# An LSTM's recurrent matmuls read 32 columns instead of 8 or 16, and the cast and the subtraction of a gate's share stand in two steps

## The chip, the cores and the metric

One NeuronCore of a Trainium2 chip runs the whole program. The metric is device time in microseconds, the median of the runs. Besides these there is one execution recorded by the hardware profiler; every duration below is from it.

## What is computed

The input `x` has 8 sequences of 512 tokens with 256 features. A gated mixture of experts is computed on it, an attention on that, and the result is added to `x`. Then comes the part that this document is about: an LSTM over the 512 tokens, followed by a routed feed-forward on its hidden states, again added.

```python
xW = jnp.einsum('ntd,dg->ntg', x, Wx) + b            # 4 gates of 256

def step(carry, xw_t):
    prev_h, prev_c = carry
    a = xw_t + prev_h @ Wh
    i = sigmoid(a[:, :Hdim]);          f = sigmoid(a[:, Hdim:2*Hdim])
    o = sigmoid(a[:, 2*Hdim:3*Hdim]);  g = tanh(a[:, 3*Hdim:])
    next_c = f * prev_c + i * g
    next_h = o * jnp.tanh(next_c)
    return (next_h, next_c), next_h

# then, on the hidden states hs of all steps:
idx = argmax(softmax(hs @ router_w + router_b)); gate = its probability
out = gate * (hs @ expert_w[idx] + expert_b[idx])     # 8 experts of 256x256
```

## The kernel before

Three stages follow each other: the mixture (`mixture`), the attention (`attention`) and the recurrence (`recurrence`, lines 1148 to 1583). The change touches the recurrence and one line of the mixture's POOL program, which prepares tiles for the recurrence (`small_things`, line 353).

**Layout.** A step handles 8 batch rows (`B` = 8). The 1024 gate columns are 8 groups (`GC`) of 128, which lie on the partitions; the batch lies on the free axis. Group order is f (2 groups), g and i (4), o (2). Every float32 value is held as two float16 parts, high and low. `hs` is a ring of 32 slots (`RING`) with the hidden states: 128 partitions, 2 halves of the features (`KD`), high or low part, 32 x 8 columns. `whh` and `whl` are the high and the low part of the recurrent weights.

**One step on TensorE (PE), lines 1341 to 1359.** The gates accumulate in three PSUM banks, `f_ps`, `gi_ps`, `o_ps`. A gate group takes 16 adjacent columns: 8 that sum the high hidden part's products, 8 for the low part's. `put_share` (line 1268) opens the sum: a matmul with the identity copies the token's own share from `now`, 16 columns per group. `low_products` (line 1251) adds `whl` times the high hidden part, 8 columns; `high_products` (line 1259) adds `whh` times both parts, 16 columns. With 2 feature halves a step has 16 matmuls of the first kind and 16 of the second, and 3 put_share matmuls. Order in PE's queue: put f, put g and i, (hidden state's high part ready) low f, low gi, (low part ready) high f, high gi, then put, low and high of o, then `side`, the side work of this step.

**The rest of a step.** DVE sums the two column sets of a bank into `pre_f`, `pre_gi`, `pre_o`, columns of the same bank (line 1546, three reductions), ACT takes the sigmoids, DVE multiplies f with the cell (L1550) and runs the scan that updates the cell (L1553), ACT takes tanh (L1413), and DVE writes the hidden state: high part (L1557), full (L1559), low part (L1561).

**Blocks of 16 steps.** The 512 steps are 32 blocks (`SUBS`) of 16 (`SB`). Within a block PE's `side` does, per step i: the routing of the previous block (i = 0 and 1), its expert matmuls of 512 columns (`expert_pair`, two in most steps, one in every fourth), and from i = 3 to i = 14 four matmuls of 128 columns of the *next* block's share `x @ Wx` (`share_term`, L1287, six matmuls for each of 8 gate groups c; number n stands in step 3 + n // 4). Before the first of them PE waits for `xs_done`, the two float16 parts of the next block's input. In the last block there is no next share.

**POOL's jobs (lines 1437 to 1465).** At the head of each of its steps POOL waits until the low part of this step's hidden state is written (`lo_ready`, line 1464). It then copies or splits the next block's input (i = 0: `xt`, i = 1: `xs_h`, i = 2: `xs_l`, L1456) or, for gate group c in the step where ACT has copied its share out of PSUM (c = 0 to 7: i = 4, 5, 7, 8, 10, 11, 13, 14), casts it to float16 (L1441) and subtracts to get the low part (L1443), both into `now`. PE waits at i = 0 for all 8 groups of its block (`now_done`, line 1344). ACT may overwrite a share buffer (two, used in turn) when the group two before is done (line 1383).

Semaphores order everything; nothing is planned by a scheduler, each engine runs its program in the order written.

Of the kernel before, what the change touches and what calls it, by code (L numbers as in the profile page):

```python
# [9 lines left out]
ALU = mybir.AluOpType  # L10
# [3 lines left out]
P = 128  # L14
B, L, D = 8, 512, 256
KD = D // P
# [173 lines left out]
def mixture(nc, xT, w1, w2, biases, gating_inputs, context, ahead, later):  # L190
# [10 lines left out]
    with ExitStack() as ctx:  # L201
        s = Scope(nc, ctx)
# [8 lines left out]
        g = s.sb("gelu", [P, GELUS, L])  # L211
# [126 lines left out]
        def _(pool):  # L338
# [8 lines left out]
            def then(ins):  # L347

                steps_done[0] += 1
                ins.then_inc(prepared, 1)  # L350
                pool.wait_ge(prepared, steps_done[0])

            def small_things():
                pool.wait_ge(later_in, 16 * len(later.loads))
                then(pool.tensor_scalar(later.gbias[:, :], later.gbias[:, :], UP, None, ALU.mult))
                then(pool.tensor_scalar(later.gbias[:, 2:4], later.gbias[:, 2:4], 2.0, None, ALU.mult))
                then(pool.tensor_scalar(later.rraw[:, :, :], later.rraw[:, :, :], UP, None, ALU.mult))
                then(pool.tensor_copy(later.wrh[:, :, :], later.rraw[:, :, :]))
                then(pool.tensor_tensor(later.wrl[:, :, :], later.rraw[:, :, :], later.wrh[:, :, :], ALU.subtract))
                then(pool.tensor_copy(later.ident16[:, :], later.ident[:, :]))  # L360
                then(pool.memset(later.ones2[:, :], 1.0))
                last = slice((RING - 1) * B, RING * B)
                then(pool.tensor_copy(later.hs[:, :, 0, last], later.h0[:, :, :]))
                then(pool.tensor_tensor(later.hs[:, :, 1, last], later.h0[:, :, :], later.hs[:, :, 0, last],
                                        ALU.subtract))
                then(pool.memset(later.steps3[:, :, :], 0.0))
                then(pool.memset(later.halves_of_one(), -0.5))
                then(pool.memset(later.ones_between(), 1.0))
                then(pool.memset(later.cells[:, 1, :], 0.0))
# [728 lines left out]
GC = GATES * D // P  # L1098
# [9 lines left out]
CHUNK = 512  # L1108
STORES = 24
GATE_STEPS = 11  # L1110
HALF = D // 2


# [34 lines left out]
def recurrence(nc, ahead, x1, out):  # L1148
# [16 lines left out]
    with ExitStack() as ctx:  # L1165
        s = Scope(nc, ctx)
        wxh, wxl, whh, whl, wrh, wrl = ahead.wxh, ahead.wxl, ahead.whh, ahead.whl, ahead.wrh, ahead.wrl
        gbias, rbias, count, ident, ident16, ones2 = (
            ahead.gbias, ahead.rbias, ahead.count, ahead.ident, ahead.ident16, ahead.ones2)
        hs, steps3, cells = ahead.hs, ahead.steps3, ahead.cells  # L1170
# [3 lines left out]
        share = s.sb("share", [P, 2, SB * B])  # L1174
# [24 lines left out]
        pool_seen = s.sem("pool_seen")  # L1199
        block = ctx.enter_context(nc.Block())  # L1200

        pre_f, pre_gi, pre_o = f_ps[:, 64:64 + 2 * B], gi_ps[:, 64:64 + 4 * B], o_ps[:, 64:64 + 2 * B]
        addends, factors = steps3[:, :, 0:TRIPLE], steps3[:, :, TRIPLE:2 * TRIPLE]

        def third(a, n):
# [19 lines left out]
        def share_step(n):  # L1225

            return 3 + n // 4

        def x_of(sub):

            return x1[:, :, :, bass.ds(SB * sub, SB)].rearrange("p k b t -> p k t b")
# [18 lines left out]
        def _(pe):  # L1250
            def low_products(bank, slot, g0, g1):

                for g in range(g0, g1):
                    for k in range(KD):
                        pe.matmul(bank[:, (g - g0) * 2 * B:(g - g0) * 2 * B + B], whl[:, k, g * P:(g + 1) * P],  # L1255
                                  hs[:, k, 0, slot * B:(slot + 1) * B], start=False, stop=False,
                                  skip_group_check=True)

            def high_products(bank, slot, g0, g1):

                for g in range(g0, g1):
                    for k in range(KD):
                        mm = pe.matmul(bank[:, (g - g0) * 2 * B:(g - g0 + 1) * 2 * B], whh[:, k, g * P:(g + 1) * P],  # L1263
                                       hs[:, k, :, slot * B:(slot + 1) * B], start=False, stop=True,
                                       skip_group_check=True)
                return mm

            def put_share(par, i, bank, a, z):

                pe.matmul(bank[:, 0:(z - a) * 2 * B], ident16[:, :],  # L1270
                          now[:, par, i, a:z, :].rearrange("p g n -> p (g n)"), start=True, stop=False,
                          skip_group_check=True)

            def share_term(sub, n):

                c, n = divmod(n, 6)
                bank = share_ps[c % 2]
                if n == 0:
                    if isinstance(sub, int) and sub == 0:
                        if c > 1:  # L1280
                            pe.wait_ge(now_done, c - 1)
                    else:
                        pe.wait_ge(share_done, GC * (sub - 1) + c + 1)
                    if c == 0:
                        pe.wait_ge(xs_done, sub + 1)
                w, x, k = [(w, x, k) for w, x in ((wxh, xs_h), (wxh, xs_l), (wxl, xs_h)) for k in range(KD)][n]
                mm = pe.matmul(bank[:, 0:SB * B], w[:, k, P * c:P * (c + 1)],  # L1287
                               x[:, k, :, :].rearrange("p t b -> p (t b)"), start=(n == 0), stop=(n == 5))
                if n == 5:
                    mm.then_inc(share_full, 1)  # L1290
# [139 lines left out]
        @block.gpsimd  # L1430
        def _(pool):
            def when(sem, value):

                pool.wait_ge(sem, value)
                pool.nop().then_inc(pool_seen, 1)

            def split_share(sub, c, par):

                when(share_done, GC * (sub - 1) + c + 3)
                src = share[:, c % 2, :].rearrange("p (t b) -> p t b", b=B)  # L1440
                pool.tensor_copy(now[:, par, :, c, 0:B], src).then_inc(now_hi_done, 1)  # L1441
                when(now_hi_done, GC * sub + c + 1)
                pool.tensor_tensor(now[:, par, :, c, B:2 * B], src, now[:, par, :, c, 0:B], ALU.subtract  # L1443
                                   ).then_inc(now_done, 1)

            def jobs(sub, par, i, routing, sharing):
                m = sub - 1
                if routing and i == 0:
                    if not (isinstance(m, int) and m == 0):
                        when(xt_full, m)  # L1450
                    pool.tensor_copy(xt[:, :, :, :], x_of(m)).then_inc(xt_done, 1)
                if sharing and i == 1:
                    pool.tensor_copy(xs_h[:, :, :, :], x_of(sub + 1)).then_inc(xs_hi_done, 1)
                if sharing and i == 2:
                    when(xs_hi_done, sub + 2)
                    pool.tensor_tensor(xs_l[:, :, :, :], x_of(sub + 1), xs_h[:, :, :, :], ALU.subtract  # L1456
                                       ).then_inc(xs_done, 1)
                if sharing:
                    for c in range(GC):
                        if share_step(6 * c + 5) == i:  # L1460
                            split_share(sub + 1, c, 1 - par)

            def step(sub, par, i, routing, sharing):
                when(lo_ready, SB * sub + i + 2)
                jobs(sub, par, i, routing, sharing)

            def body(u, first=False, last=False):
                for par in range(2):
                    for i in range(SB):
                        step(2 * u + par, par, i, not (first and par == 0), not (last and par == 1))  # L1470

            pool.nop().then_inc(hi_ready, 1)
            pool.nop().then_inc(lo_ready, 1)
            turns(pool, body)
            jobs(SUBS, 0, 0, True, False)

        @block.vector
        def _(dve):
# [61 lines left out]
            def step(sub, par, i, routing, adding):  # L1540
                T, p, slot = SB * sub + i, i % 2, SB * par + i
                for bank, n, pre, full, added in ((f_ps, 2, pre_f, f_full, f_added),
                                                  (gi_ps, 4, pre_gi, gi_full, gi_added),
                                                  (o_ps, 2, pre_o, o_full, o_added)):
                    dve.wait_ge(full, T + 1)
                    dve.tensor_reduce(pre.rearrange("p (g b) -> p g b", b=B),  # L1546
                                      bank[:, 0:n * 2 * B].rearrange("p (g s b) -> p g b s", g=n, s=2),
                                      AX.X, ALU.add).then_inc(added, 1)
                dve.wait_ge(f_done, T + 2)
                dve.tensor_tensor(third(addends[:, p, :], 2), f[:, p, :], cell_of(1 - p), ALU.mult  # L1550
# [17 lines left out]
                        step(2 * u + par, par, i, not (first and par == 0), not first)  # L1568

            dve.wait_ge(xs_hi_done, 1)  # L1570
            dve.tensor_tensor(xs_l[:, :, :, :], x_of(0), xs_h[:, :, :, :], ALU.subtract).then_inc(xs_done, 1)
            for c in range(GC):
                dve.wait_ge(now_hi_done, c + 1)
                dve.scalar_tensor_tensor(out=now[:, 0, :, c, B:2 * B],
# [138 lines left out]
```

## Time and profile before

| | us |
|---|---|
| median of 3 runs | 2887.79 |
| lowest, highest | 2885.98, 2890.15 |
| profiled execution's own time | 2890.27 |
| its span, first to last instruction | 2888.2 |

| engine | busy us | share of the span |
|---|---|---|
| PE (matmul) | 2716.6 | 94% |
| PEld (weight load) | 2180.1 | 75% |
| DVE | 2069.4 | 72% |
| ACT | 1428.5 | 49% |
| POOL | 669.5 | 23% |

Matmuls are pipelined and the ends of their records are modelled, so starts say more than durations, and a busy PE is not PE at its peak. "Granted clock" is TensorE's clock as a share of 2.4 GHz; it has two levels, 0.5 and 1. A row of a timeline has the start, the duration, the engine, the line in the kernel, the operation, output and inputs, shapes and the count of merged instructions; in brackets stands how long the engine had been idle and what ended it. Rows of different engines overlap.

### The profile page before, as it was taken

To read this page: it belongs to the slowest core of one execution; us is meant where nothing else is said; L and a number is where in the kernel's file an instruction comes from. 1 tells how busy PE (TensorE), PEld (TensorE's weight loads), DVE (VectorE), ACT (ScalarE), POOL (GpSimd) and SP (SyncE) were. 2 spreads that over 40 slices of the span, in tenths; PEclk is the share of its full clock that TensorE was granted. 3 is DMA by queue.
4 is the path that set the end of the run, shared out by engine and by line. 5 is a ranking of instruction groups with operands and counts; after the bars stand their busy time and mean duration, and the time that the engine had idled before them with its cause. 6 is when DMAs were issued, how large, how long until landed. Compare 5 with 4: busy or idle time off the path is not lost. (4 is left out here: it accounts for less than half of the span.)

```text
span 2888.2 us, 79531 instructions
## 1 busy us (share of the span) xinstructions
PE 2716.6 (94%) x29014; PEld 2180.1 (75%) x29014; DVE 2069.4 (72%) x7112; ACT 1428.5 (49%) x4214; POOL 669.5 (23%) x981
## 2 busy tenths in 40 slices
PE   3899999979999999999999979999999999999998
PEld 3788888858888888888888866666666666666665
DVE  7667667747666766766676657777777777777777
ACT  2455545535555555555555544444444444444443
POOL 2022224412222222222222212222222222222220
PEclk7999999989999999999999975665655655565656
DMA  3433344236554654555465520000000000000000
GB/s 126 139 134 125 134 136 151 91 138 195 166 184 160 199 176 158 196 163 185 158 198 175 178 78 4 6 6 6 7 6 6 6 7 6 6 7 6 6 6 7
DMA packets 130721, 277.51 MB, mean 96 GB/s; under 512 B 18118, under 2 KB 47046, under 8 KB 124328
## 3 DMA queue, kind: packets, MB, share of 16 engines
q1 hardware_dynamic: 123848, 252.66, 27.0%
q0 software_dynamic: 3584, 14.70, 1.3%
q10 hardware_dynamic: 3008, 6.39, 0.6%
q8 instruction: 179, 2.93, 0.4%
q14 instruction: 102, 0.84, 0.1%
HBM read 175.12 MB, written 98.57 MB: 95 GB/s over the span
## 5 line engine op out<-in xcount | busy, mean ns | idle before, releaser
L972 POOL TENSOR_TENSOR prob<-prob,rinv 128x512 f32<-128x512 f32 x256 | 259.9, 1042 | 829.3 <-DVE rinv L1018 827.7
L1406 ACT ACTIVATE forget<-f_ps 128x16 f32<-128x16 f32 x512 | 94.3, 184 | 445.0 <-DVE f_ps L1546 444.9
L1322 PE MATMUL ffn_ps<-weh,hs 128*128 128x512 f16 x512 | 273.3, 588 | 0.0
L908 ACT ACTIVATE prob<-prob,nmax 128x512 f32<-128x512 f32 x256 | 184.4, 721 | 164.2 <-DVE nmax L1010 164.2
L1441 POOL CAST now<-share 128x128 f16<-128x128 f32 x248 | 72.2, 291 | 629.1 <-ACT share L1384 411.3
L1025 DVE COPY dist<-dist_ps 128x320 f32<-128x320 f32 x256 | 124.9, 488 | 121.5 <-PE dist_ps L728 121.5
L1255 PE MATMUL f_ps<-hs,whl 128*128 128x8 f16 x2048 | 136.9, 173 | 75.1 <-DVE hs L1557 72.7
L1557 DVE TENSOR_TENSOR hs<-out_gate,tc 128x16 f16<-128x16 f32 x512 | 89.8, 175 | 132.9 <-ACT tc L1413 131.8
L1263 PE MATMUL gi_ps<-hs,whh 128*128 128x16 f16 x4096 | 182.7, 173 | 0.0
L1255 PE MATMUL gi_ps<-hs,whl 128*128 128x8 f16 x4096 | 179.8, 167 | 0.0
L1255 PEld LDWEIGHTS f_ps<-hs,whl 128*128 128x128 f16 x2048 | 97.3, 106 | 108.5 <-DVE hs L1557 103.0
L1534 DVE SCALAR_TENSOR_TENSOR acc<-ffn_ps,pick,acc 128x128 f32<-128x128 f32 x512 | 173.8, 342 | 4.4 <-PE ffn_ps L1322 4.4
L1413 ACT ACTIVATE tc<-cells 128x16 f32<-128x16 f32 x512 | 114.2, 223 | 126.3 <-DVE cells L1553 126.3
L461 DVE TENSOR_TENSOR h_lo<-gelu,h_hi 128x512 fp32r<-128x512 f32 x192 | 140.1, 769 | 49.1 <-ACT h_hi L322 48.9
L1010 DVE CUSTOM_DVE_ANT_0 prob<-bank,prob 128x512 f32<-128x512 f32 x256 | 170.0, 685 | 1.7 <-PE bank L728 0.5
L916 ACT COPY dist<-dist_ps 128x320 f32<-128x320 f32 x256 | 108.8, 425 | 114.0 <-PE dist_ps L728 110.8
L728 PE MATMUL bank<-part,wh 128*128 128x512 f32 x512 | 164.7, 403 | 0.1
L728 PE MATMUL dist_ps<-rel_h,qp_h 128*128 128x320 f32 x512 | 161.2, 315 | 1.8 <-DVE qp_l L999 1.5
L1546 DVE TENSOR_REDUCE f_ps<-f_ps 128x16 f32<-128x32 f32 x512 | 102.3, 200 | 84.1 <-PE f_ps L1263 54.9
L728 PE MATMUL dist_ps<-rel_l,qp_h 128*128 128x320 f32 x512 | 159.5, 312 | 0.0
L728 PE MATMUL dist_ps<-rel_h,qp_l 128*128 128x320 f32 x512 | 159.4, 311 | 0.0
L992 DVE TENSOR_TENSOR pt_l<-bank,pt_h 128x512 fp32r<-128x512 f32 x256 | 158.5, 681 | 0.5 <-ACT pt_h L893 0.5
(229 smaller groups left out, 8486.7 us busy)
## 6 DMA issues: line engine op xcount, KB each, us to landing
skew<-dist SPq DMA_DIRECT2D x256, 320.0 KB, 2.8
prob<-skew SPq DMA_DIRECT2D x256, 256.0 KB, 2.9
raw<-in_w_dram SPq DMA_DIRECT2D x48, 1024.0 KB, 5.3
part<-context SPq DMA_DIRECT2D x34, 1024.0 KB, 5.1
context<-split POOLq DMA_DIRECT2D x8, 1024.0 KB, 5.1
x_raw<-in_xT_dram SPq DMA_DIRECT2D x8, 512.0 KB, 5.9
x<-in_xT_dram ACTq DMA_DIRECT2D x4, 1024.0 KB, 9.5
raw_w<-in_wqkvo_dram SPq DMA_DIRECT2D x4, 1024.0 KB, 6.4
```

Of the source, the lines that this page charges most:

```text
L461: dve.tensor_tensor(h_lo[:, oc, :], g[:, oc % GELUS, :], h_hi[:, oc, :].bitcast(F32), ALU.subtract).then_inc(lo_done, 1)
L728: mm = pe.matmul(out, a, x, start=start and i == 0, stop=stop and i == len(terms) - 1)
L908: act.activation(prob[:, i, :], prob[:, i, :], ACT.Exp, scale=-1.0, bias=nmax[:, i:i + 1], accum_out=total[:, i:i + 1]).then_inc(exp_done, 1)
L972: pool.tensor_tensor(prob[:, i, :], prob[:, i, :], rinv[:, i:i + 1].to_broadcast([P, L]), ALU.mult).then_inc(prob_done, 1)
L992: dve.tensor_tensor(lo, view(banks[BANK[name]][:, :]), hi.bitcast(F32), ALU.subtract).then_inc(freed, 1)
L1010: dve.tensor_tensor_reduce(out=prob[:, i, :], in0=banks[BANK[f"s{slot}.{q}"]][:, :], in1=prob[:, i, :], scale=-1.0, scalar=3.0e38, op0=ALU ...
L1025: dve.tensor_copy(dist[:, q, HALF_WIN:WIN], dist_ps[1][:, 0:HALF_WIN]).then_inc(dist_right, 1)
L1255: pe.matmul(bank[:, (g - g0) * 2 * B:(g - g0) * 2 * B + B], whl[:, k, g * P:(g + 1) * P], hs[:, k, 0, slot * B:(slot + 1) * B], start=Fals ...
L1263: mm = pe.matmul(bank[:, (g - g0) * 2 * B:(g - g0 + 1) * 2 * B], whh[:, k, g * P:(g + 1) * P], hs[:, k, :, slot * B:(slot + 1) * B], start ...
L1322: mm = pe.matmul(bank[:, :], hidden(par, part, k), w[:, k, cols], start=False, stop=(n == 6))
L1413: act.activation(tc[:, p, :], cell_of(p), ACT.Tanh, scale=2.0).then_inc(tanh_done, 1)
L1534: dve.scalar_tensor_tensor(out=acc[:, buf, cols], in0=ffn_ps[n // 4 % 2][:, (e % 2) * D + HALF * half: (e % 2) * D + HALF * (half + 1)], s ...
```

## The change

- **Columns of a recurrent matmul.** `low_products` reads 4 ring slots, 32 columns, ending with the one that is wanted (the first slots of the ring: beginning at slot 0), and `high_products` reads two slots with both parts, 32 columns. The other slots' products fall on columns beside the group's own that nobody reads. A group therefore takes 72 columns (`SPAN`): its own high columns at 24, its low columns 32 later. put_share, the reductions and `pre_*` follow that layout through `gate_columns`; put_share writes 16 columns per group as before.
- **`hs` is cleared** by POOL in `small_things`, since slots are read that no step has written yet.
- **POOL's pieces.** `split_share` is parted: `share_high` (cast) stays in its step, `share_low` (subtraction) comes one step later, ahead of a cast that stands there. The subtraction into `xs_l` is cut into two feature halves, in steps 2 and 3. `xs_done` now counts halves; PE still waits for it ahead of its first share matmul of the next block, in step 3, and for `now_done` at step 0.

```diff
@@ small_things, mixture's POOL program
+                then(pool.memset(later.hs[:, :, :, :], 0.0))
@@ constants
+OWN, SPAN, APART = 3 * B, 9 * B, 4 * B
@@ recurrence
-        pre_f, pre_gi, pre_o = f_ps[:, 64:64 + 2 * B], gi_ps[:, 64:64 + 4 * B], o_ps[:, 64:64 + 2 * B]
+        pre_f, pre_gi, pre_o = f_ps[:, 384:384 + 2 * B], gi_ps[:, 384:384 + 4 * B], o_ps[:, 384:384 + 2 * B]
+
+        def gate_columns(bank, n):
+
+            own = bank[:, OWN:OWN + SPAN * n].rearrange("p (g x) -> p g x", g=n)[:, :, 0:2 * APART]
+            return own.rearrange("p g (s x) -> p g s x", s=2)[:, :, :, 0:B]
@@ TensorE
             def low_products(bank, slot, g0, g1):
+                first = max(slot - 3, 0)
                 for g in range(g0, g1):
+                    at = OWN + SPAN * (g - g0) - B * (slot - first)
                     for k in range(KD):
-                        pe.matmul(bank[:, (g - g0) * 2 * B:(g - g0) * 2 * B + B], whl[:, k, g * P:(g + 1) * P],
-                                  hs[:, k, 0, slot * B:(slot + 1) * B], start=False, stop=False,
+                        pe.matmul(bank[:, at:at + 4 * B], whl[:, k, g * P:(g + 1) * P],
+                                  hs[:, k, 0, first * B:(first + 4) * B], start=False, stop=False,
                                   skip_group_check=True)
             def high_products(bank, slot, g0, g1):
+                first = slot - slot % 2
                 for g in range(g0, g1):
+                    at = OWN + SPAN * (g - g0) - B * (slot - first)
+                    out = bank[:, at:at + 2 * APART].rearrange("p (s n) -> p s n", s=2)[:, :, 0:2 * B]
                     for k in range(KD):
-                        mm = pe.matmul(bank[:, (g - g0) * 2 * B:(g - g0 + 1) * 2 * B], whh[:, k, g * P:(g + 1) * P],
-                                       hs[:, k, :, slot * B:(slot + 1) * B], start=False, stop=True,
-                                       skip_group_check=True)
+                        mm = pe.matmul(out, whh[:, k, g * P:(g + 1) * P], hs[:, k, :, first * B:(first + 2) * B],
+                                       start=False, stop=True, skip_group_check=True)
             def put_share(par, i, bank, a, z):
-                pe.matmul(bank[:, 0:(z - a) * 2 * B], ident16[:, :],
-                          now[:, par, i, a:z, :].rearrange("p g n -> p (g n)"), start=True, stop=False,
+                pe.matmul(gate_columns(bank, z - a), ident16[:, :],
+                          now[:, par, i, a:z, :].rearrange("p g (s b) -> p g s b", s=2), start=True, stop=False,
                           skip_group_check=True)
@@ share_term
                     if c == 0:
-                        pe.wait_ge(xs_done, sub + 1)
+                        pe.wait_ge(xs_done, KD * sub + KD)
@@ POOL
-            def split_share(sub, c, par):
+            def share_high(sub, c, par):
                 when(share_done, GC * (sub - 1) + c + 3)
...
+            def share_low(sub, c, par):
+
                 when(now_hi_done, GC * sub + c + 1)
...
             def jobs(sub, par, i, routing, sharing):
                 m = sub - 1
+                if sharing:
+                    for c in range(GC):
+                        if share_step(6 * c + 5) + 1 == i:
+                            share_low(sub + 1, c, 1 - par)
...
-                if sharing and i == 2:
+                if sharing and i in (2, 3):
+                    k = i - 2
                     when(xs_hi_done, sub + 2)
-                    pool.tensor_tensor(xs_l[:, :, :, :], x_of(sub + 1), xs_h[:, :, :, :], ALU.subtract
+                    pool.tensor_tensor(xs_l[:, k, :, :], x_of(sub + 1)[:, k, :, :], xs_h[:, k, :, :], ALU.subtract
                                        ).then_inc(xs_done, 1)
                 if sharing:
                     for c in range(GC):
                         if share_step(6 * c + 5) == i:
-                            split_share(sub + 1, c, 1 - par)
+                            share_high(sub + 1, c, 1 - par)
@@ DVE
-                                      bank[:, 0:n * 2 * B].rearrange("p (g s b) -> p g b s", g=n, s=2),
+                                      gate_columns(bank, n).rearrange("p g s b -> p g b s"),
...
-            dve.tensor_tensor(xs_l[:, :, :, :], x_of(0), xs_h[:, :, :, :], ALU.subtract).then_inc(xs_done, 1)
+            dve.tensor_tensor(xs_l[:, :, :, :], x_of(0), xs_h[:, :, :, :], ALU.subtract).then_inc(xs_done, KD)
```

## Rows read from the trace of the kernel before

**Rows 1.** The page: granted TensorE clock in 40 slices of the span, in tenths.
```profile
PEclk7999999989999999999999975665655655565656
```

**Rows 2.** Windows: length, busy time (instructions) per engine, granted clock, DMA share, GB/s.
```profile
850.00:1640.00 790.00, 789.70 (x4469) 693.31 (x4469) 544.95 (x1245) 460.89 (x1009) 190.93 (x188) 1.00 0.54 176
1702.00:2871.00 1169.00, 1080.07 (x20524) 787.59 (x20524) 908.43 (x4924) 507.59 (x2388) 242.64 (x589) 0.60 0.02 6
```

**Rows 3.** One line's instructions: count, min/median/max ns, first and last start.
```profile
L1557 DVE TENSOR_TENSOR hs<-out_gate,tc x512: 174/176/177, 1704.1 to 2871.8; 128x16 f16<-128x16 f32 x171
```

**Rows 4.** Timeline: a step at half clock without a stall.
```profile
2178.34 0.18 DVE L1557 TENSOR_TENSOR hs<-out_gate,tc 128x16 f16<-128x16 f32 x1 [0.23 <-ACT tc L1413]
...
2179.23 0.19 PE L1270 MATMUL o_ps<-now,ident 128*128 128x32 f16 x1
...
2179.26 0.25 PE L1255 MATMUL o_ps<-hs,whl 128*128 128x8 f16 x4
...
2179.77 0.17 DVE L1550 TENSOR_TENSOR steps<-forget,cells 128x16 f32<-128x16 f32 x1
...
2180.52 0.18 DVE L1557 TENSOR_TENSOR hs<-out_gate,tc 128x16 f16<-128x16 f32 x1
```

**Rows 5.** Timeline: a step at full clock without a stall.
```profile
2192.44 0.17 DVE L1557 TENSOR_TENSOR hs<-out_gate,tc 128x16 f16<-128x16 f32 x1 [0.29 <-ACT tc L1413]
...
2192.67 0.26 PE L1255 MATMUL f_ps<-hs,whl 128*128 128x8 f16 x4 [0.15 <-DVE hs L1557]
...
2193.72 0.27 PE L1287 MATMUL share_ps<-xs_h,wxl 128*128 128x128 f16 x2
...
2193.80 0.17 DVE L1550 TENSOR_TENSOR steps<-forget,cells 128x16 f32<-128x16 f32 x1
...
2193.94 0.18 PE L1270 MATMUL f_ps<-now,ident 128*128 128x32 f16 x1
...
2194.55 0.17 DVE L1557 TENSOR_TENSOR hs<-out_gate,tc 128x16 f16<-128x16 f32 x1 [0.29 <-ACT tc L1413]
```

**Rows 6.** Timeline: a block's last subtraction and the next block's step 0.
```profile
2175.11 0.43 POOL L1443 TENSOR_TENSOR now<-share,now 128x128 f16<-128x128 f32 x1 [0.18 <-POOL now L1441]
2175.16 0.42 DVE L1550 TENSOR_TENSOR steps<-forget,cells 128x16 f32<-128x16 f32 x1
...
2175.59 0.21 PE L1270 MATMUL f_ps<-now,ident 128*128 128x32 f16 x1
...
2176.39 0.27 PE L1255 MATMUL f_ps<-hs,whl 128*128 128x8 f16 x4 [0.52 <-DVE hs L1557]
```

**Rows 7.** Groups of the recurrence: count, busy us, mean ns, idle before.
```profile
L1263 PE MATMUL gi_ps<-hs,whh 128*128 128x16 f16 x4096 | 182.7, 173 | 0.0
...
L1550 DVE TENSOR_TENSOR steps<-forget,cells 128x16 f32<-128x16 f32 x512 | 116.3, 227 | 0.0
...
L1270 PE MATMUL gi_ps<-now,ident 128*128 128x64 f16 x512 | 108.3, 211 | 1.0
...
L1443 POOL TENSOR_TENSOR now<-share,now 128x128 f16<-128x128 f32 x248 | 106.4, 429 | 45.8 <-POOL now L1441 45.8
```

**Rows 8.** Timeline: hidden state of step 1 and the product after it.
```profile
2143.58 0.18 DVE L1557 TENSOR_TENSOR hs<-out_gate,tc 128x16 f16<-128x16 f32 x1
...
2144.24 0.27 PE L1255 MATMUL f_ps<-hs,whl 128*128 128x8 f16 x4
```

**Rows 9.** Timeline: steps 2 and 3, POOL's subtraction into `xs_l`.
```profile
2146.19 0.17 DVE L1557 TENSOR_TENSOR hs<-out_gate,tc 128x16 f16<-128x16 f32 x1 [0.16 <-ACT tc L1413]
...
2146.94 0.81 POOL L1456 TENSOR_TENSOR xs_l<-x,xs_h 128x256 f16<-128x256 f32 x1 [2.10 <-DVE hs L1561]
...
2147.89 0.37 PE L1287 MATMUL share_ps<-xs_h,wxh 128*128 128x128 f16 x2
```

**Rows 10.** Chain of waits, one piece: start, us, what.
```profile
2152.97 0.43 PE share_ps L1287 x4
```

**Rows 11.** Waits: who waited for whom, total us, times, longest.
```profile
POOL context L416 <- DVE split L492: 286.5, 8, 69.0
```

More of the change, by code:

```diff
@@ L1435, in when @@
                 pool.nop().then_inc(pool_seen, 1)
-            def split_share(sub, c, par):
+            def share_high(sub, c, par):
                 when(share_done, GC * (sub - 1) + c + 3)
-                src = share[:, c % 2, :].rearrange("p (t b) -> p t b", b=B)
-                pool.tensor_copy(now[:, par, :, c, 0:B], src).then_inc(now_hi_done, 1)
+                pool.tensor_copy(now[:, par, :, c, 0:B], share[:, c % 2, :].rearrange("p (t b) -> p t b", b=B)
+                                 ).then_inc(now_hi_done, 1)
+            def share_low(sub, c, par):
                 when(now_hi_done, GC * sub + c + 1)
-                pool.tensor_tensor(now[:, par, :, c, B:2 * B], src, now[:, par, :, c, 0:B], ALU.subtract
-                                   ).then_inc(now_done, 1)
+                pool.tensor_tensor(now[:, par, :, c, B:2 * B], share[:, c % 2, :].rearrange("p (t b) -> p t b", b=B),
+                                   now[:, par, :, c, 0:B], ALU.subtract).then_inc(now_done, 1)
             def jobs(sub, par, i, routing, sharing):
                 m = sub - 1
+                if sharing:
+                    for c in range(GC):
+                        if share_step(6 * c + 5) + 1 == i:
+                            share_low(sub + 1, c, 1 - par)
                 if routing and i == 0:
```

## The prediction

> **What bounds the kernel now.** I read the page's busy shares and its clock line first: TensorE's granted clock is full until slice 23 and then stands between 0.5 and 0.7 [rows 1]. The windows by stage say the same: 1.00 in the attention stretch, 0.60 over the recurrence, where PE is busy 1080 of 1169 us [rows 2]. The levels are 1.2 and 2.4 GHz, so 0.60 is about a fifth of the time at the full level. The change lives in this stage alone, but for one memset.
>
> The recurrence is a loop of 512 steps; the first write of the hidden state starts at 1704.1 and the last at 2871.8 [rows 3]: 1167.7 us over 511 intervals, 2.285 us each. The timeline of one step shows the loop: hidden state (L1557), first recurrent product of f (L1255), the f, gi and o products, three DVE reductions, L1550, the scan, tanh, L1557 again. A clean step at half clock takes 2180.52 - 2178.34 = 2.18 us, L1550 starting 1.43 after L1557 [rows 4]. At full clock a clean one takes 2.11, L1550 starts after 1.36, and the first product 0.23 after L1557 [rows 5], as at half clock. So the loop is bound by latency through PE, DVE and ACT; the clock is worth 0.07 of a clean step.
>
> What lies above that has two causes. First, POOL's subtraction holds up L1550: it started at 2175.16 and took 0.42, ending just as POOL's 0.43 from 2175.11 was over [rows 6]. Its floor is 0.170 (the 0.17 of rows 4 and 5); the group took 116.3 us [rows 7], so 116.3 - 512 x 0.170 = 29.3 us are lost to this. Second, PE comes late with the product because its side work (expert and share matmuls) runs at half clock: behind step 1's side work it starts 0.66 after L1557 [rows 8]. The mixture 0.8 x 2.18 + 0.2 x 2.11 = 2.166, x 511 = 1107, leaves 1167.7 - 1107 - 29.3 = 31 us for this, 1 us per block of 16 steps.
>
> **The change part by part.** I count 31 blocks of 16 steps: in all but the last one the next block's share is prepared, and only there the moved POOL work exists.
>
> *Wait at step 3, +43 us.* The subtraction into xs_l is cut into halves, in steps 2 and 3 of POOL. POOL's step 3 waits for the hidden state of step 3, but PE's share matmuls of step 3 wait for both halves, and they stand in PE's queue ahead of step 4's put_share and recurrent products. Today POOL's piece starts 0.75 after L1557 of step 2 and ends 0.81 later, at 2147.75, and the share matmul starts at 2147.89, when the expert matmul in front of it lets it: next to nothing waits [rows 9]. After the change the second half, 128x128 like L1443 at 0.43 [rows 7], runs from 0.75 to 1.18 after L1557 of *step 3*. PE follows 0.05 later (2175.54 to 2175.59 in rows 6), so four share matmuls start at 1.23. From there to the first product: at full clock 0.22 to put_share (2193.72 to 2193.94, rows 5) and some 0.06 more, 1.51; at half clock four share matmuls take 0.43 [rows 10], and with 0.10 more it is 1.76. Against 0.23 that is 1.28 to 1.53 a block, 40 to 47 us in all. I take 1.4: 43.
>
> *Wait at the block's border, +33 us.* The subtraction of the last gate share (c = 7) goes from step 14 to step 15, behind step 15's hidden state, and step 0 of the next block may not put its shares before it is there. Today this subtraction ends at 2175.54, 0.85 before the product needs it at 2176.39 [rows 6]. Afterwards it runs from 0.74 to 1.17 after L1557 of step 15, PE puts f and gi at 1.22, and the first product starts at 1.30 instead of 0.23: 1.07 x 31 = 33 us (1.04 to 1.12 a block). Queued behind this wait are the put_share and all products, and DVE, ACT and POOL wait for these: nothing covers it. The other casts and subtractions have no such reader: their result is needed only at the border, and ACT's next copy into the same share buffer is two gates on.
>
> *POOL against L1550, -17 us.* All subtractions of shares now start 0.74 after L1557 and end at 1.17, before L1550 at 1.36 to 1.43. The 29.3 us go. But in steps 5, 8, 11 and 14 a cast follows the subtraction. With the gap of 0.18 between two POOL pieces (in the subtraction's own row, rows 6) it runs from 1.35 to 1.64, over L1550's start. If it holds L1550 as the subtraction does, L1550 ends at 1.67 instead of 1.56 to 1.60: up to 0.10 x 4 x 31 = 12 us come back. No row shows a cast over L1550's start, so the bounds are 0 and 12; the nearest row is the subtraction, also a POOL instruction that reads `share`, and I take 12. The Trainium skill (SBUF — State Buffer, section "Who interferes with whom") says that a DVE instruction with two SBUF inputs contends with a GpSimd instruction that reads SBUF, the later one blocking until the other ends; L1550 of rows 6 behaves so against the subtraction, and by the rule the cast, which reads SBUF too, blocks as well: it gives the 12, without it 0 is as good.
>
> *Clock, -21 us.* The recurrent matmuls of a step feed 16 x 32 + 16 x 32 columns instead of 16 x 8 + 16 x 16, put_share 128 as before: 1152 columns instead of 512, beside up to 1536 of side work. PE streams densely in attention and has the full clock there [rows 2]; in the recurrence it gets it a fifth of the time. I expect about four fifths: 0.6 x 511 x 0.07 = 21 us. Bounds: none, if the grant does not move, and 0.8 x 511 x 0.07 = 29. The two new waits leave PE idle for more than 1 us each, with step 15 thin in side work, so I don't expect the full level throughout. The Trainium skill (TensorE: Matmul & The Clock Gate, section "What's actually happening") calls the half clock the default, which activity of the array releases; by that wider matmuls lift the clock and the new idle lets it fall.
>
> *PE's lateness, -15 us.* At full clock the side work is half as long and the 31 us vanish. But the worst two places, step 1 (0.43 a block) and step 4, are just behind the two new waits, where the clock is most likely at half. I take half; bounds 0 and 31.
>
> *Wider matmuls, +4 us.* Successive recurrent matmuls start some 27 ns apart whether 8 or 16 columns. At half clock 32 columns stream in 27 ns (a quarter of a share matmul of 128, of which four take 0.43 [rows 10]), so the pitch stays; the 32-column put of o_ps is followed by its successor 0.03 later [rows 4]. What grows is the last matmul before each reduction: 173 ns at 16 columns, 211 at 64 [rows 7], so 13 ns for 32, half that at full clock: 3 to 7 us. If the pitch did rise to 30 ns, 33 matmuls would cost 0.1 us a step, 50 us at half clock; this is the far bound and I hold it unlikely. DVE's reductions read as many elements, with other strides: nothing.
>
> *The rest, -4 us.* The memset of hs, 1024 elements, costs POOL below 4 x 0.81 (the 256-element piece of rows 9), 3.2 us, behind which lies 286.5 us of waiting for DVE in that stage [rows 11]: nothing. The work after the last hidden state, from 2871.8 on, is partly expert matmuls at half clock: 0 to 6 us.
>
> Sum: 43 + 33 - 17 - 21 - 15 + 4 - 4 = +23. On the profiled execution's 2890.3 us that gives 2913; the median of the runs shown is 2.5 us lower, 2887.8, so I forecast **2911 us**, 0.8% slower.
>
> **Rivals.**
> A, *the clock stays where it is*. For it: PE is at 92% busy already and has 0.60. Then nothing of lateness comes back, the waits cost 47 + 33, POOL gives 29 - 8, wider ends cost 7, and some of today's full stretches are lost to the new idle (up to 7): +66, near 2954.
> B, *the gains outrun the waits*: faster. One mechanism, the grant at full level from wait to wait, so that no side matmul is late anywhere. The waits at their full-clock price are 40 + 33; against them 29 (clock) + 31 (lateness) + 29 (cast harmless) - 3 + 6: -19, 2869. It decides for faster once more than about 90% of the recurrence is at full clock; against it stand the idle stretches that the change itself makes. With the cast blocking it is 2881.
> C, *the waits don't bind*: PE finds both results ready. Then 76 us less, 2835. It needs POOL not to wait for the step's hidden state, and the code has that wait at the head of every POOL step.
> D, the gains just cancel the waits: 2882 to 2894.
>
> **How the numbers follow.** Forecast (2895 to 2932) 0.61, A 0.14, B 0.11, C 0.05, D 0.09. A change under 0.2%, 6 us, can't be told from none here. Faster: B and C, 0.16. Same: D, 0.09. Slower: 0.75. The range leaves out C and the far end of A and of B: 2877 to 2948.
>
> **What would show it.** In the changed kernel's trace PE's first share matmul of step 3 starts 1.2 us after step 3's hidden state, released by POOL's second half of xs_l, and the first product of step 4 1.5 to 1.8 after it; put_share of step 0 is released by POOL's subtraction, with the product at 1.3. L1550's mean falls from 227 to about 195 ns, never over a subtraction, and in steps 5, 8, 11 and 14 to 0.27 under a cast. The recurrence's granted clock is 0.85 to 0.95. Clean steps stay at 2.11 to 2.13. The forecast is wrong if either wait is short, if clean steps grow by 0.1 (pitch), or if the clock stays at 0.6.

## The result

The changed kernel takes 2919.82 us (median of 4 runs, 2917.82 to 2920.63) against 2888.03 before (4 runs): ratio 1.0109, 95% interval 1.0094 to 1.0123, 32 us slower. The forecast was 2911, 0.8% slower. The profiled execution took 2919.2 us, its span 2917.2.

The page's clock line and the windows of the changed kernel, columns as in [rows 1] and [rows 2]:

```profile
PEclk7999999989999999999999978888888988888887
```

```profile
1702.00:2901.00 1199.00, 933.54 (x20489) 713.12 (x20489) 878.00 (x4918) 495.71 (x2387) 241.60 (x620) 0.85 0.02 6
```

The granted clock in the recurrence rose from 0.60 to 0.85 [rows 2], PE's busy time fell from 1080 to 934 us, and yet the stretch is longer. One line's instructions, as in [rows 3]:

```profile
L1577 DVE TENSOR_TENSOR hs<-out_gate,tc x512: 174/176/177, 1704.8 to 2903.4; 128x16 f16<-128x16 f32 x171
```

The 511 intervals take 1198.6 us instead of 1167.7, 30.9 more. That is the whole change: ahead of the recurrence 0.8 us were added and behind it 2.6 went.

The timeline behind step 3's hidden state, to be held against [rows 9] (here L1577 is the hidden state, L1476 the subtraction into `xs_l`, L1299 a share matmul, L1265 the first product):

```profile
2163.67 0.17 DVE L1577 TENSOR_TENSOR hs<-out_gate,tc 128x16 f16<-128x16 f32 x1 [0.23 <-ACT tc L1425]
...
2164.41 0.50 POOL L1476 TENSOR_TENSOR xs_l<-x,xs_h 128x128 f16<-128x128 f32 x1 [1.61 <-DVE hs L1581]
...
2165.06 0.37 PE L1299 MATMUL share_ps<-xs_h,wxh 128*128 128x128 f16 x2 [2.06 <-POOL xs_l L1476]
...
2165.44 0.23 PE L1282 MATMUL f_ps<-now,ident 128*128 128x32 f16 x1
...
2165.54 0.29 PE L1265 MATMUL f_ps<-hs,whl 128*128 128x32 f16 x4
```

PE stood 2.06 us until POOL's second half was there and then had four share matmuls to run; the product starts 1.87 us after the hidden state that it reads. The mean over the 31 blocks, taken from such starts, is 1.81, and 0.23 is what it would be. The border, to be held against [rows 6] (L1458 is group 7's subtraction, L1282 put_share):

```profile
2191.27 0.18 DVE L1577 TENSOR_TENSOR hs<-out_gate,tc 128x16 f16<-128x16 f32 x1 [0.29 <-ACT tc L1425]
...
2192.02 0.43 POOL L1458 TENSOR_TENSOR now<-share,now 128x128 f16<-128x128 f32 x1 [1.45 <-DVE hs L1581]
...
2192.50 0.19 PE L1282 MATMUL f_ps<-now,ident 128*128 128x32 f16 x1 [1.90 <-POOL now L1458]
...
2192.57 0.25 PE L1265 MATMUL f_ps<-hs,whl 128*128 128x32 f16 x4
```

1.30 us from hidden state to product, where 0.23 was possible, in every block. The list of waits (total us, times, longest us) says how many: both stand 31 times, some 2 us each from PE's side. Before, PE waited for these two 0.7 and 6.2 us in all.

```profile
PE share_ps L1299 <- POOL xs_l L1476: 63.9, 31, 2.3
PE f_ps L1282 <- POOL now L1458: 59.2, 31, 2.1
```

Groups of the recurrence, as in [rows 7]:

```profile
L1276 PE MATMUL gi_ps<-hs,whh 128*128 128x32 f16 x4096 | 183.3, 179 | 0.0
...
L1570 DVE TENSOR_TENSOR steps<-forget,cells 128x16 f32<-128x16 f32 x512 | 88.5, 173 | 0.0
...
L1476 POOL TENSOR_TENSOR xs_l<-x,xs_h 128x128 f16<-128x128 f32 x62 | 31.0, 499 | 114.6 <-DVE hs L1581 114.6
```

The multiplication that POOL held up, L1550 before and L1570 now, went from 116.3 to 88.5 us: 27.8 us gained. Two of the 512 were still held, not under a subtraction or a cast but under POOL's copy into `xt`:

```profile
2233.30 0.61 POOL L1470 COPY xt<-x 128x256 f32<-128x256 f32 x1 [3.02 <-DVE hs L1581]
2233.71 0.23 DVE L1570 TENSOR_TENSOR steps<-forget,cells 128x16 f32<-128x16 f32 x1
```

### The profile page after: what moved, and what is told of

Read it like the earlier page. It is cut to its first block and busy times, and to the rows that moved or that the text cites. A ratio compares the mean times of both kernels' runs of the same rounds, so it can differ in the third digit from the quotient of the medians.

```text
span 2917.2 us, 79595 instructions
## 1 busy us (share of the span) xinstructions
PE 2567.1 (88%) x29014; PEld 2105.0 (72%) x29014; DVE 2040.7 (70%) x7112; ACT 1415.6 (49%) x4214; POOL 668.4 (23%) x1013
## 5 line engine op out<-in xcount | busy, mean ns | idle before, releaser
L1265 PE MATMUL f_ps<-hs,whl 128*128 128x32 f16 x2048 | 139.8, 184 | 136.8 <-DVE hs L1577 136.4
L1265 PEld LDWEIGHTS f_ps<-hs,whl 128*128 128x128 f16 x2048 | 91.3, 101 | 176.6 <-DVE hs L1577 175.9
L1334 PE MATMUL ffn_ps<-weh,hs 128*128 128x512 f16 x512 | 215.1, 469 | 0.0
L1458 POOL TENSOR_TENSOR now<-share,now 128x128 f16<-128x128 f32 x248 | 106.4, 429 | 416.4 <-DVE hs L1581 414.4
L1265 PE MATMUL gi_ps<-hs,whl 128*128 128x32 f16 x4096 | 183.7, 180 | 0.0
L1276 PE MATMUL gi_ps<-hs,whh 128*128 128x32 f16 x4096 | 183.3, 179 | 0.0
L1577 DVE TENSOR_TENSOR hs<-out_gate,tc 128x16 f16<-128x16 f32 x512 | 89.9, 176 | 133.0 <-ACT tc L1425 132.0
```

The costliest lines, as they stand in the source:

```text
L1265: pe.matmul(bank[:, at:at + 4 * B], whl[:, k, g * P:(g + 1) * P], hs[:, k, 0, first * B:(first + 4) * B], start=False, stop=False, skip_gr ...
L1276: mm = pe.matmul(out, whh[:, k, g * P:(g + 1) * P], hs[:, k, :, first * B:(first + 2) * B], start=False, stop=True, skip_group_check=True)
L1334: mm = pe.matmul(bank[:, :], hidden(par, part, k), w[:, k, cols], start=False, stop=(n == 6))
L1577: dve.tensor_tensor(hs[:, :, 0, slot * B:(slot + 1) * B], halves(o[:, p, :]), halves(tc[:, p, :]), ALU.mult).then_inc(hi_ready, 1)
```

## The experiments

Theory W: two new waits cost some 80 us, everything else in the change gains. Theory N: the wide matmuls cost the time. "Wide" below means 32 columns, "clock" the granted clock between 1702 and 2800 us; it is 0.60 before and 0.85 in the changed kernel. The kernel before was run again beside each group of experiments (medians 2887.4 to 2889.0), and a ratio is against the runs beside it; a difference between kernels of two groups is uncertain by 1 or 2 us for that.

| kernel | us | ratio to before | clock |
|---|---|---|---|
| changed kernel | 2919.8 | 1.0109 (1.0094 to 1.0123) | 0.85 |
| POOL's part alone | 2950.7 | 1.0227 (1.0210 to 1.0244) | 0.61 |
| wide matmuls alone | 2858.8 | 0.9910 (0.9888 to 0.9931) | 0.90 |
| changed, xs_l whole in step 2 | 2863.5 | 0.9926 (0.9909 to 0.9943) | 0.89 |
| changed, group 7 in step 14 | 2881.7 | 0.9981 (0.9969 to 0.9992) | 0.86 |
| changed, both undone | 2823.6 | 0.9773 (0.9751 to 0.9795) | 0.91 |
| terms last, first version | 2875.7 | 0.9956 (0.9941 to 0.9972) | 0.86 |
| terms last, second version | 2829.1 | 0.9788 (0.9770 to 0.9807) | 0.90 |
| the same with idle matmuls | 2814.9 | 0.9745 (0.9718 to 0.9771) | 0.96 |

### One part of the change at a time

POOL's part alone: the diff without the hunks on `low_products`, `high_products`, `put_share`, `gate_columns` and `pre_*`.

> The kernel before with the POOL part of the change alone: 8 and 16 columns as before, but the xs_l halves in steps 2 and 3 and the subtractions one step later. Theory W (the change loses by two new waits, 1.5 us at step 3 and 1.07 us at the block's border, 31 times each, and gains elsewhere): +80 for the waits, -29 for L1550 no longer held, +7 since the new idle takes away what full clock there was: 2946 us (2935 to 2955), granted clock in the recurrence near 0.5. Rival N (the wide matmuls themselves cost the time, the waits only coincide with slack): 2888 - 29 = 2859.

The wide matmuls alone:

```diff
-                        if share_step(6 * c + 5) + 1 == i:
-                            share_low(sub + 1, c, 1 - par)
+                        pass
...
-                if sharing and i in (2, 3):
-                    k = i - 2
+                if sharing and i == 2:
...
                             share_high(sub + 1, c, 1 - par)
+                            share_low(sub + 1, c, 1 - par)
```

> The change with POOL's order of before: 32 columns, but both halves of xs_l in step 2 and each subtraction behind its cast in the same step. Theory W: no new wait; PE hardly late, -25; clean steps at full clock, -14; POOL still holds L1550, some 35 instead of 29 us since L1550 comes earlier at full clock: 2854 us (2838 to 2866), recurrence's clock above 0.9. Rival N: slower than before, 2888 + 32 + 29 = 2949 or so, with clean steps above 2.18.

2950.7 and 2858.8 us: against the runs of the kernel before beside them, 2887.8, that is +63 and -29. The two add up to +34, and the whole change measures +32, so in the total the parts hardly touch each other. Theory N is out. (The columns and the new layout of the banks went together here; the layout alone was not run.) The waits of the first kernel are those of the change:

```profile
PE share_ps L1295 <- POOL xs_l L1472: 58.1, 31, 2.3
PE f_ps L1278 <- POOL now L1454: 56.2, 31, 2.1
```

One point of the first expectation missed: I had the clock fall to 0.5 behind the new idle; it stayed at 0.61. In the second kernel the gain came with the clock, 0.90: what the products came late beyond 0.23 us fell from 32 to 14 us over the 511 intervals, and the chain from first product to multiplication shrank by 15. POOL's subtractions lie over L1550's place again, and cost 32 us (L1569 is that line here; 119.1 - 512 x 0.170), where I expected 35:

```profile
L1569 DVE TENSOR_TENSOR steps<-forget,cells 128x16 f32<-128x16 f32 x512 | 119.1, 233 | 0.0
```

### One wait at a time

The whole subtraction in step 2, all else as changed:

```diff
-                if sharing and i in (2, 3):
-                    k = i - 2
+                if sharing and i == 2:
                     when(xs_hi_done, sub + 2)
-                    pool.tensor_tensor(xs_l[:, k, :, :], x_of(sub + 1)[:, k, :, :], xs_h[:, k, :, :], ALU.subtract
-                                       ).then_inc(xs_done, 1)
+                    pool.tensor_tensor(xs_l[:, :, :, :], x_of(sub + 1), xs_h[:, :, :, :], ALU.subtract
+                                       ).then_inc(xs_done, KD)
```

> The changed kernel with one thing undone: the subtraction into xs_l whole, in step 2. Theory W: -47 for the wait of step 3, and 5 to 10 more since the clock no longer falls behind it and step 4's product is on time: 2920 - 55 = 2865 (2855 to 2875), the product after step 3's hidden state at 0.23 us instead of 1.75. Rival N: 2920 within 10.

Group 7's subtraction behind its cast:

```diff
-                        if share_step(6 * c + 5) + 1 == i:
+                        if c < GC - 1 and share_step(6 * c + 5) + 1 == i:
...
                             share_high(sub + 1, c, 1 - par)
+                            if c == GC - 1:
+                                share_low(sub + 1, c, 1 - par)
```

> The changed kernel with one thing undone: the subtraction of gate group 7 behind its cast in step 14. Theory W: -33 for the wait at the border, +4 for L1550 held once a block, and -8 to -13 since the clock is higher behind the border and step 1's product comes on time: 2920 - 40 = 2880 (2872 to 2890), the product of step 0 at 0.23 us instead of 1.30. Rival N: 2920 within 10.

Both edits together:

> The changed kernel with both waits undone: xs_l whole in step 2, gate group 7's subtraction in step 14. Theory W, additive from the two runs before it: 2920 - 56 - 38 = 2826, or some 3 us below, since behind neither place the clock falls; 2815 to 2832. Clean steps 2.12 us throughout, but step 1 still late (0.6 us), as it is at half clock in the run with the wide matmuls alone too. Rival (another wait was hidden beneath the two): above 2840, with some product later than 0.3 us after its hidden state in a step other than 1.

-56, -38 and -96 us against the changed kernel, each inside its range; the first two add up to 94. So each wait is worth its own stall and a little more, and under them lay no third: with both undone, no product's mean is later than 0.24 us but the one behind step 1's hidden state, 0.56. The little more, 7 us beside 49 and 5 beside 33, is in the steps behind the wait: with xs_l whole the product behind step 4's hidden state comes at 0.23, at 0.41 in the changed kernel. The 4 us that I had allowed for group 7's subtraction against L1550 did not come: it started 1.59 us after the hidden state in the mean, behind L1550's start at 1.37.

### A version without the waits that keeps the split

> A version that keeps POOL's split pieces and still has no new wait: the share terms that read xs_l come last (PE waits for xs_l before the fifth matmul of group 0, in step 4), and the 48 share matmuls are spread over steps 3 to 13 instead of 3 to 14, so that group 7's subtraction falls in step 14. Theory W: as with both waits undone, less 1.7 us for xs_l whole over L1550 in step 2, but step 15 has less side work in front of it: 2815 to 2832. Rival: packing the share matmuls denser makes PE late in some steps, 2840 or more.

It took 2875.7 us and missed its range. The wait at step 3 was still there, the product 1.44 us after its hidden state in the mean: I had packed the share matmuls as `3 + n * 11 // 48`, by which the fifth, the one that waits for `xs_l`, still stands in step 3. The second version:

```diff
-            return 3 + n // 4
+            return 3 if n < 4 else 4 + (n - 4) * 10 // 44
...
-                        pe.wait_ge(xs_done, KD * sub + KD)
-                w, x, k = [(w, x, k) for w, x in ((wxh, xs_h), (wxh, xs_l), (wxl, xs_h)) for k in range(KD)][n]
+                        pe.wait_ge(xs_hi_done, sub + 1)
+                if n == 4 and c == 0:
+                    pe.wait_ge(xs_done, KD * sub + KD)
+                w, x, k = [(w, x, k) for w, x in ((wxh, xs_h), (wxl, xs_h), (wxh, xs_l)) for k in range(KD)][n]
```

> The version before it with its slip mended: there the fifth matmul of group 0, which waits for xs_l, fell into step 3 because the matmuls were packed denser, and the wait at step 3 stayed (product 1.40 us after its hidden state, 2876 us). Now four matmuls stand in step 3 and the fifth in step 4. Theory W: no product later than 0.25 us except in step 1; 2822 us (2814 to 2832). If the time stays near 2876, the wait is not what held step 4.

2829.1 us, inside, though some 5 above the version with both waits undone. What is left is above all the product behind step 1's hidden state: 0.66 in the mean, all others at 0.23 to 0.26. The windows of this kernel, one for each interval between hidden states from step 15 to step 2 of a block (the granted clock is the third figure from the end), and two rows of its timeline:

```profile
2119.22:2121.34 2.12, 1.89 (x41) 1.26 (x42) 1.72 (x10) 0.78 (x4) 0.00 (x0) 0.84 0.00 0
2121.34:2123.54 2.20, 2.08 (x39) 1.68 (x38) 2.00 (x12) 0.83 (x5) 0.62 (x1) 0.50 0.00 0
2123.54:2126.03 2.49, 2.17 (x41) 1.32 (x39) 2.02 (x14) 1.30 (x7) 0.63 (x1) 0.89 0.05 13
```

```profile
2123.54 0.18 DVE L1579 TENSOR_TENSOR hs<-out_gate,tc 128x16 f16<-128x16 f32 x1
...
2124.15 0.25 PE L1265 MATMUL f_ps<-hs,whl 128*128 128x32 f16 x4
```

The clock stands at its lower level behind the border, where side work is thin, and step 1's two transposes and two expert matmuls, issued at that level, make the product start at 0.61. This is [rows 8] once more. Two idle matmuls in step 15, whose result nobody reads, should hold the clock up:

```diff
+                if routing and sharing and i == SB - 1:
+                    pe.wait_ge(acc_init, m + 2)
+                    for _ in range(2):
+                        pe.matmul(rx_ps[:, :], ident16[:, :], whh[:, 0, 0:512], start=True, stop=True)
```

> The same with two idle matmuls of 512 columns in step 15's side work, whose result nobody reads. Theory C (step 1's product is late, 0.6 us, because the clock falls to half behind the thin steps 15 and 0): the granted clock at step 1 goes up from 0.5 to near 1, its product comes at 0.23 to 0.3, and 31 x 0.35 = 11 us go: 2811 (2805 to 2817). Rival (step 1 is late because its transposes wait for POOL and DVE, whatever the clock): time within 4 us of the version without them, or more by the work added.

```profile
2114.58:2116.70 2.12, 1.83 (x43) 1.35 (x43) 1.72 (x11) 0.78 (x4) 0.00 (x0) 1.00 0.00 0
2116.70:2118.82 2.12, 1.71 (x38) 1.36 (x39) 1.99 (x12) 0.81 (x5) 0.62 (x1) 1.00 0.00 0
2118.82:2120.95 2.13, 1.78 (x40) 1.23 (x38) 1.89 (x14) 1.22 (x7) 0.63 (x1) 1.00 0.06 15
```

```profile
2118.82 0.18 DVE L1583 TENSOR_TENSOR hs<-out_gate,tc 128x16 f16<-128x16 f32 x1
...
2119.06 0.27 PE L1265 MATMUL f_ps<-hs,whl 128*128 128x32 f16 x4
```

The same three intervals stand at full clock and the product comes at 0.24. Over the 31 blocks the second and third interval went from 0.55 and 0.65 to 0.95 and 0.92 in the mean, and the product from 0.66 to 0.29. The kernel takes 2814.9 us: 14 us less, for more work on PE. It beats the kernel before by 2.6% (2.3 to 2.8) and the changed one by 105 us.

### Does a cast on POOL hold up DVE as the subtraction does?

The changed kernel's casts can't tell: those that run over L1570's start end at most 0.09 us behind it, well inside the 0.17 that it needs anyway. So POOL got more to do in steps 4, 7, 10 and 13, on top of the version with both waits undone (2823.6 us).

```diff
+            def spare_ops(c):
+                for n in range(3):
...
+                    pool.tensor_copy(spare[:, n, 0:SB * B], share[:, c % 2, :]).then_inc(spare_done, 1)
...
+                if c in (0, 2, 4, 6):
+                    spare_ops(c)
```

> Both waits undone, and in steps 4, 7, 10 and 13 three more casts of the share (into a spare tile) behind the cast, so that casts run over L1550 and the scan. Question: does a cast hold DVE's L1550 as the subtraction does? Theory P (any POOL instruction that reads SBUF holds it): L1550 in 4 x 31 steps takes 0.25 to 0.45 us instead of 0.17, 10 to 30 us in all. Theory Q (only a POOL instruction with two inputs holds it): all 512 at 0.17 and the time within 5 us of that with both waits undone.

> The same with three memsets of a spare tile (256 float16 a partition each) in place of the three casts, so POOL only writes at that time. Theory P with reads as the cause: L1550 and the scan stay at 0.17 and 0.26. If any POOL instruction holds DVE, reading or not: L1550 longer in these steps as well.

One run each: 2830.0 and 2826.0 us. By time this is neither theory's number: the casts cost neither 10 to 30 us nor less than 5. The trace says more: 14 multiplications were held under a spare cast, 1.5 us in all (3 of the 6 us above 2823.6 lie ahead of the recurrence, and one run does not carry the rest), and none under a memset. Which ones are held is a matter of phase. Two places of the kernel with casts (L1458 is the row of three casts, L1585 is L1550 of before):

```profile
1729.52 0.77 POOL L1458 CAST spare<-share 128x128 f16<-128x128 f32 x3
1729.99 0.32 DVE L1585 TENSOR_TENSOR steps<-forget,cells 128x16 f32<-128x16 f32 x1
...
2071.03 0.77 POOL L1458 CAST spare<-share 128x128 f16<-128x128 f32 x3
2071.44 0.17 DVE L1585 TENSOR_TENSOR steps<-forget,cells 128x16 f32<-128x16 f32 x1
```

In the first the third cast starts together with the multiplication and runs until 1730.29, and the multiplication until 1730.31, nearly twice its length; in the second the second cast ends some 0.12 after the multiplication's start and the third finds it running, so nothing shows. Ten multiplications of that kernel were held in the first manner, four by a cast that ended 0.18 to 0.22 behind their start. I meant to cover L1550 whatever the phase:

```diff
-                    pool.tensor_copy(spare[:, n, 0:SB * B], share[:, c % 2, :]).then_inc(spare_done, 1)
+                pool.tensor_copy(spare[:, :], x1[:, 0, 0, 0:384]).then_inc(spare_done, 1)
```

> Both waits undone, and in steps 4, 7, 10 and 13 one more cast of 384 elements a partition (from a static tile) behind the cast, so that it covers L1550's start whatever the phase. Theory P: L1550 ends 0.03 us after the cast, so it takes 0.3 to 0.6 us in 124 steps: 20 to 50 us more than the 2824 with both waits undone. Theory Q (two inputs on POOL needed): L1550 at 0.17 and 2824 within 5 us.

> The same with a memset of 768 float16 a partition in the cast's place, which only writes: by theory P with POOL's read as the cause L1550 stays at 0.17 and the time at 2824 within 5 us; if writing counts as well, as much longer as with the cast.

2825.0 and 2822.2 us, one run each. By time alone the cast's number is theory Q's, within 5 us of 2824. But the long cast missed its aim: it took 0.51 and nearly always ended 0.03 to 0.11 behind L1550's start, within the 0.17 that L1550 needs anyway. Where POOL came later, three times, it held it, as here. The memset ended 0.22 to 0.63 behind L1550's start in 124 steps and never held it, nor the scan:

```profile
1784.25 0.51 POOL L1457 CAST spare<-x 128x384 f16<-128x384 f32 x1
1784.36 0.43 DVE L1584 TENSOR_TENSOR steps<-forget,cells 128x16 f32<-128x16 f32 x1
```

```profile
2004.32 0.74 POOL L1457 MEMSET spare<- 128x768 f16 x1
...
2004.72 0.17 DVE L1584 TENSOR_TENSOR steps<-forget,cells 128x16 f32<-128x16 f32 x1
2004.93 0.26 DVE L1587 TENSOR_TENSOR_SCAN cells<-steps 128x48 f32<-128x48 f32 x1
```

So a cast, with one input, does hold a DVE instruction with two inputs, until 0.03 us behind the cast's end, and a POOL instruction that only writes does not. That is what the Trainium skill says (SBUF — State Buffer, section "Who interferes with whom"): contention with a GpSimd instruction that reads SBUF, not with one that only writes it. The 17 held multiplications are the evidence, with those under the copy into `xt`, one input too, two of them in the changed kernel; a run in which every one is covered by a cast was not made, so what it would cost in time is open.

## Why the prediction came out as it did

The sign, the two waits and their places were right; the sum, +23, was 9 us short of the +32 of the medians and 6 short of the +29 of the two traces, with misses of both signs inside. By its steps, measured on the sums over the 511 intervals of the two traces:

- *Wait at step 3*, 43 forecast: (1.81 - 0.23) x 31 = 49, above the range of 40 to 47. Half of the subtraction took 0.50, not the 0.43 of the other subtraction of that size, and PE's first share matmul started 0.15 behind its end, not 0.05. The product came at 1.66 in the 9 blocks in which the share matmuls ran at full clock, at 1.86 in the others, all or nearly all at half clock; 1.51 and 1.76 were forecast.
- *Wait at the border*, 33 forecast: (1.30 - 0.23) x 31 = 33.
- *POOL against L1550*, -17 forecast, -28 measured, and -2 more from the scan, which the subtraction had held 13 times and now never does (longest 0.47 and 0.26). Here a step failed. I let the cast start 0.18 behind the subtraction, as the gap in [rows 6] was, and so run over L1550. But that gap is POOL waiting for its own result; the cast waits for ACT's share, which is long there, and starts without any gap, so it ends 0.04 us behind L1570's start where 0.28 was forecast:

```profile
2189.90 0.43 POOL L1458 TENSOR_TENSOR now<-share,now 128x128 f16<-128x128 f32 x1 [1.85 <-DVE hs L1581]
2190.27 0.29 POOL L1452 CAST now<-share 128x128 f16<-128x128 f32 x1
2190.52 0.17 DVE L1570 TENSOR_TENSOR steps<-forget,cells 128x16 f32<-128x16 f32 x1
```

That a cast holds the multiplication was right (the last experiments), the overlap to which I applied it wasn't there.

- *Clock*, -21, and *wider matmuls*, +4: together -11, the chain from first product to L1550 shrinking from 1.181 to 1.159 us a step in the mean. A clean step took 2.12 at full clock, as the last line of the forecast had it. The share of time at full clock was 0.7 rather than 0.8. The distance from one recurrent matmul's start to the next did not change: 27 ns at half clock and 25 at full in both kernels.
- *PE's lateness*, -15: -10. Steps 1 and 4 kept it (product at 0.65 and 0.41), as feared, and more of it than half: 22 of 32 us.
- *The rest*, -4: -2, outside the 511 intervals.

49 + 33 - 28 - 2 - 11 - 10 - 2 = 29, as in the span. So the forecast came as near as it did partly by luck: a gain that was sized 13 us too small (POOL's) stood against two that were sized 11 too large in all and a wait that was 6 dearer. Two slips of the working change little: an undisturbed L1550 at full clock ends at 1.53, not 1.56, and rival A's terms add up to +66 only without its last, the lost stretches.

Rival A is out by the clock, 0.85; C by the waits' rows. B named the right mechanism, the clock between the waits, but not its reach. An estimate from these figures: with the 22 us of lateness gone, the chain at the 1.14 of full-clock steps (10 us) and the first wait at 1.66 in every block (4 us), the changed kernel would be some 5 us faster than before; only the removal of the waits made the change pay, by 64. That there is a wait at step 3 can be read from the code alone: the new semaphore count puts PE's step 3 behind POOL's step 3. Its length took the profile: POOL's piece starts 0.74 us behind the hidden state.

The Trainium skill (TensorE: Matmul & The Clock Gate, section "What's actually happening") says that the lower clock is the default and activity releases it. This case agrees in direction: 0.60 to 0.90 with wide matmuls alone, and 0.90 to 0.96 with two idle ones a block.

## What to carry to other kernels

When work moves a step later on one engine, ask of every semaphore that it feeds which step of the *other* engine reads it, and where that engine's queue stands at that time: a split in two halves is harmless only if the reader waits for the second half where the second half is read. A matmul wider than it needs to be can be worth it when the distance between matmul starts doesn't grow with the columns and neighbouring work is bound by TensorE's clock, and then thin places are worth filling too. Try the parts of a mixed change apart: here one was worth -29 us and the other +63, and the latter without its two waits is a gain as well (2858.8 us without it, 2823.6 with).

## What the hardware did that I had not expected

- A gap between two POOL instructions is not a fixed cost: 0.18 us where the second waits for the first's result, none (the records overlap by 0.06) where what it waits for is already there.
- POOL's cast of 384 elements from adjacent addresses took 0.51 us, one of 128 from the share 0.29: time per element isn't a constant of the operation.
- The high products' matmuls into `gi_ps` took 174 ns with 16 columns and 188 with 32 at half clock, 169 and 176 at full (medians; the means of [rows 7] mix the two levels), and a clean full-clock step grew by 0.01 us only: doubling or quadrupling the columns was nearly free.
- Two idle matmuls of 512 columns in one step in 16 raised the granted clock in the two steps behind the border from 0.55 and 0.65 to 0.95 and 0.92.
- POOL's hold on DVE is not for the subtraction alone: the copy into `xt`, a cast and, before the change, a subtraction over the scan held a DVE instruction, a memset of 0.74 us did not.
